# Squares of a head as 16 rows of the score product, in place of a shift row from a sum of squares

## What was changed

The shift row of the query stack and everything that made it go: the C products, `c_rows`, its scratch and its loads. GpSimd now makes `q_sq` in two passes (the fp32 square, then times -1/16384 as fp16), and these 16 rows of a head are stored and loaded as rows 48 to 63 of the key stack's and query stack's layout: the key stack has a constant in rows 32 to 47 (against the query's squares) and lo rows in 48 to 63; the score product contracts over 64 rows. The constant part of the shift becomes the bias of the exponential. In place of a check on the smallest shift, VectorE checks all softmax sums against a largest value in each `normalise`, and the result of it is collected at the end. Chunk 0 of the features (heads 0 to 7) is transposed, projected, split and stored for both halves of the tokens before chunk 1, in each batch; loads of a head group wait for its own chunk only. The split of `w_fc` on VectorE moves ahead of the last two q splits, and the wait for `wp_split` moves from ahead of the first score to the first sums.

```diff
-ROWS = 64 + 49
+ROWS = 64 + 64
-PREP = [(XT, k) for k in range(4)] + [(Q, k) for k in range(4)] + [(C, k) for k in range(2)]
+PREP = [(kind, 2 * chunk + half) for chunk in range(KD) for kind in (XT, Q) for half in range(NH)]
-PLAIN = [(XT, 2, 0, 0), (XT, 3, 1, 0), (Q, 0, 1, -1), (Q, 1, 3, 0), (Q, 2, 3, -1), (Q, 3, 5, 0), (C, 0, 5, -1), (C, 1, 7, 0)]
+PLAIN = [(XT, 2, 0, 0), (XT, 3, 1, 0), (Q, 0, 1, -1), (Q, 1, 3, 0), (Q, 2, 3, -1), (Q, 3, 5, 0)]
...
-            parts, base = q_scratch.rearrange("(i w) s e n -> w s e i n", w=2)[odd], BASES[odd]
-            return [(stack[base + row:base + row + DH, at, :], parts[part, :, at, :])
-                    for stack, order in ((key_stack, (0, 0, 1)), (query_stack, (0, 1, 0))) for row, part in zip((0, 16, 33), order)]
+            rows, base = q_scratch.rearrange("(i w) s e n -> w (s e) i n", w=2)[odd], BASES[odd]
+            return [(stack[base + to:base + to + size, at, :], rows[row:row + size, at, :])
+                    for stack, to, row, size in ((key_stack, 0, 0, DH), (key_stack, 16, 0, DH), (key_stack, 48, DH, DH),
+                                                 (query_stack, 0, 0, 3 * DH), (query_stack, 48, 0, DH))]
...
+                def store_q(b, chunk):
+                    here = slice(8 * chunk, 8 * chunk + 8)
+                    wait_apart(sp, s.qlo_set, b * 4 + (2 * chunk + 2))
...
                     for part, q in enumerate((q_hi, q_lo)):
-                        for k in range(KD):
-                            sp.dma_start(q_scratch[8 * k:8 * k + 8, part, :, :], q[:, k, :]).then_inc(s.q_out, 16)
-                    sp.wait_ge(s.c_set, b * 2 + 2)
-                    sp.dma_start(c_scratch, c_row[:, :]).then_inc(s.c_out, 16)
-                    wait_apart(sp, s.q_out, b * 64 + 64)
+                        sp.dma_start(q_scratch[here, part, :, :], q[:, chunk, :]).then_inc(s.q_out[chunk], 16)
+                    wait_apart(sp, s.sq_set, b * 4 + (2 * chunk + 2))
+                    sp.dma_start(q_scratch[here, 2, :, :], q_sq[:, chunk, :]).then_inc(s.q_out[chunk], 16)
...
-                store_q(0)
+                store_q(0, 0)
                 load_stack(0, 0, (0, 1) if exact else (0,))
+                store_q(0, 1)
                 load_x(1)
...
-                    else:
-                        pe.wait_ge(s.sq_set, b * 4 + (2 * k + 2))
-                        for chunk in range(KD):
-                            ins = nc.tensor.matmul(bank[0:H, :], head_sum[:, chunk, :], q_sq[:, chunk, k * HALF:(k + 1) * HALF],
-                                                   start=chunk == 0, stop=chunk == KD - 1)
...
+                            if unit == 0 and isinstance(b, int) and b == 0 and not exact:
+                                pe.wait_ge(wp_split, 3)
...
-                        return nc.tensor.matmul(bank, key_stack[base:base + 49, at, j * P:(j + 1) * P],
-                                                query_stack[base:base + 49, at, half * HALF:(half + 1) * HALF], start=True, stop=True)
+                        return nc.tensor.matmul(bank, key_stack[base:base + 64, at, j * P:(j + 1) * P],
+                                                query_stack[base:base + 64, at, half * HALF:(half + 1) * HALF], start=True, stop=True)
...
-                    if first and not exact:
-                        pe.wait_ge(wp_split, 3)
...
                             nc.scalar.activation(e[:, tile % NE, :, :], scores[tile % 2][:, :, :], ACT.Exp,
-                                                 scale=4.0 if exact else SCORE_SCALE).then_inc(s.exp_done, 1)
+                                                 bias=0.0 if exact else minus_shift[:, 0:1], scale=4.0 if exact else SCORE_SCALE) \
+                                .then_inc(s.exp_done, 1)
...
+                    if not exact:
+                        dve.wait_ge(s.ok_set, b * 8 + (unit + 1))
+                        nc.vector.scalar_tensor_tensor(sum_ok[:, :, :], acc_t[:, :, sums:sums + 1], SUMMAX, sum_ok[:, :, :],
+                                                       ALU.is_le, ALU.mult).then_inc(s.ok_set, 1)
...
+                def close_bounds():
+
+                    dve.wait_ge(s.ok_set, B * 8 + 1)
+                    dve.wait_ge(used_set, 13)
+                    nc.vector.tensor_reduce(all_ok[:, :], sum_ok[:, :, :].rearrange("p c a -> p (c a)"), AX.X, ALU.min).then_inc(last_used, 1)
+                    dve.wait_ge(last_used, 1)
+                    nc.vector.scalar_tensor_tensor(used_last[:, :], all_ok[:, :], 0.5, used_most[:, :], ALU.is_lt, ALU.add).then_inc(last_used, 1)
...
-                    if kind == C:
-                        dve.wait_ge(c_init, 1)
-                        c_rows(0, k, bank)
-                if not exact:
-                    split_lo(w_fc16, fc_stage, fc_split)
+                    if (kind, k) == (XT, 3) and not exact:
+                        split_lo(w_fc16, fc_stage, fc_split)
...
                 def square_q(b, k):
-                    chunk, half = k % 2, k // 2
+                    chunk, half = k // 2, k % 2
                     cols = slice(half * HALF, (half + 1) * HALF)
                     pool.wait_ge(s.qhi_set, b * 4 + (k + 1))
-                    wait(pool, s.pe_done[C], b * 2)
-                    nc.gpsimd.tensor_tensor(q_sq[:, chunk, cols], q_hi[:, chunk, cols], q_hi[:, chunk, cols], ALU.mult).then_inc(s.sq_set, 1)
+                    wait(pool, s.sq_set, b * 4 + k)
+                    nc.gpsimd.tensor_tensor(q_product[:, :], q_hi[:, chunk, cols], q_hi[:, chunk, cols], ALU.mult).then_inc(s.sq_link, 1)
+                    wait(pool, s.q_out[chunk], b * 48)
+                    wait_apart(pool, s.sq_link, b * 4 + (k + 1))
+                    nc.gpsimd.tensor_scalar(q_sq[:, chunk, cols], q_product[:, :], -1.0 / SQUARES, None, ALU.mult).then_inc(s.sq_set, 1)
```

More of the change, by code:

```diff
@@ L55 @@
 SCORE_SCALE = 4.0 / (QS * QS)
-TWO_CROW = 0x6C006C00
-CROW = 4096.0
+TWO_SQUARES = 0x74007400
+SQUARES = 16384.0
 SHIFT = 15.5
-R2MAX = 130.0
+SUMMAX = 1.0e36
+Q2MAX = 3.96
 XS = 1024.0
@@ L92, in spike_thresholds @@
     return found
-FC, Y, PROJ, XT, Q, C = "fc", "y", "proj", "xt", "q", "c"
-COUNT = {FC: KF * NH, Y: TT // 2, PROJ: TT // 2, XT: KD * NH, Q: KD * NH, C: NH}
-PREP = [(XT, k) for k in range(4)] + [(Q, k) for k in range(4)] + [(C, k) for k in range(2)]
+FC, Y, PROJ, XT, Q = "fc", "y", "proj", "xt", "q"
+COUNT = {FC: KF * NH, Y: TT // 2, PROJ: TT // 2, XT: KD * NH, Q: KD * NH}
+PREP = [(kind, 2 * chunk + half) for chunk in range(KD) for kind in (XT, Q) for half in range(NH)]
 TAIL = [(PROJ, k) for k in range(2, 4)]
-BANK = {FC: [k % KF % 3 for k in range(16)], Y: [1, 2, 1, 2], PROJ: [2, 0, 2, 0], XT: [0, 0, 2, 0], Q: [0, 2, 2, 1], C: [1, 0]}
+BANK = {FC: [k % KF % 3 for k in range(16)], Y: [1, 2, 1, 2], PROJ: [2, 0, 2, 0], XT: [0, 0, 2, 0], Q: [0, 2, 2, 1]}
 TERMS = ((0, 0), (0, 1), (1, 0))
@@ L107 @@
 COLUMNS = {FC: 2, Y: 1, PROJ: 1}
-PLAIN = [(XT, 2, 0, 0), (XT, 3, 1, 0), (Q, 0, 1, -1), (Q, 1, 3, 0), (Q, 2, 3, -1), (Q, 3, 5, 0), (C, 0, 5, -1), (C, 1, 7, 0)]
-def prep_groups(exact):
-    return [group for group in PREP if not (exact and group[0] == C)]
+PLAIN = [(XT, 2, 0, 0), (XT, 3, 1, 0), (Q, 0, 1, -1), (Q, 1, 3, 0), (Q, 2, 3, -1), (Q, 3, 5, 0)]
 def prep_bank(n):
@@ L201, in plan @@
         for kind, k, slot in whole:
-            if not (exact and kind == C):
-                slots[slot].append((1, kind, k, None, 0, True, True))
-                ends[(1, kind, k)] = slot + 0.98
+            slots[slot].append((1, kind, k, None, 0, True, True))
+            ends[(1, kind, k)] = slot + 0.98
     if exact:
@@ L227, in __init__ @@
         self.out_done = sem(f"{way}_out_done")
-        self.q_out = sem(f"{way}_q_out")
-        self.c_out = sem(f"{way}_c_out")
+        self.q_out = [sem(f"{way}_q_out{chunk}") for chunk in range(KD)]
         self.scored = sem(f"{way}_scored")
@@ L244, in __init__ @@
         self.qlo_set = sem(f"{way}_qlo_set")
-        self.c_set = sem(f"{way}_c_set")
-        self.min_set = sem(f"{way}_min_set")
+        self.ok_set = sem(f"{way}_ok_set")
         self.cnt_link = sem(f"{way}_cnt_link")
@@ L260, in __init__ @@
         self.h_set = sem(f"{way}_h_set")
+        self.sq_link = sem(f"{way}_sq_link")
         self.sq_set = sem(f"{way}_sq_set")
@@ L294, in build @@
         b_p = sb("b_p", [P, D], FP32)
-        const = sb("const", [P, P + KD * H], FP32)
-        ident = const[:, 0:P]
-        head_sum = sb("head_sum", [P, KD, H], BF16)
+        const = sb("const", [P, P], FP32)
+        ident = const[:, :]
+        minus_shift = sb("minus_shift", [P, 1], FP32)
         minus_half = sb("minus_half", [P, TT], FP32)
@@ L307, in build @@
         q_lo = sb("q_lo", [P, KD, N], FP16)
-        q_sq = sb("q_sq", [P, KD, N], BF16)
+        q_sq = sb("q_sq", [P, KD, N], FP16)
+        q_product = sb("q_product", [P, HALF], FP32)
         key_stack = sb("key_stack", [ROWS, H // 2, N], FP16)
```

(68 more changed lines are left out.)

59 lines of the change are left out of this document (23 added, 36 removed).

## The program it belongs to

```python
xn = _layernorm(x)                       # x: 16 x 1024 x 256
q = jnp.einsum('bnhd,hed->bnhe', xh, Wq) # 16 heads of 16
scores = jnp.einsum('bnhe,bmhe->bhnm', q, q) / NORM     # NORM = 1/4
attn = jax.nn.softmax(scores, axis=-1)
res = jnp.einsum('bhnm,bmhe->bnhe', attn, q)
s = res.reshape(B, N, D) @ Wp.T + bp
h = jnp.square(jax.nn.relu(jnp.einsum('bsd,fd->bsf', xn, W_fc)))
y = jnp.einsum('bsf,df->bsd', h, W_proj)
# five steps of mem = 0.9 * mem + y - reset; spikes are counted
out = x + s * _silu(spike_count / 5)
```

## Baseline

| what | measured |
|---|---|
| TensorE busy | 2409.4 us, 97% of the span |
| ScalarE, VectorE, GpSimd busy | 81%, 62%, 29% |
| TensorE on the chain that ended last | 94% of the span |
| mean granted TensorE clock | 0.993 |
| score product (L695), 49 rows, 512 columns | 4096 times, 382 ns each |
| feedforward product (L572), 64 rows, 512 columns | 3024 times, 377 ns each |
| loads of their weights (L695, L572) | 94 and 95 ns each |
| sum of squares (L649), 512 columns | 64 times, 19.4 us busy |
| exponential of a tile (L868) | 2048 times, 1025 ns each |
| square of q_hi on GpSimd (L1226) | 64 times, 1041 ns each |
| TensorE waited for ScalarE's exponentials | 16.1 us, 38 waits |

### One profiled run, no edit

How to read it: one execution, slowest core, us unless ns; L and a number is a source line. 1 busy time by engine, 2 the same in 40 slices (tenths; PEclk the granted TensorE clock), 3 DMA queues, 4 the chain that set the end, 5 groups by cost and what they waited for, 6 DMA issues and landing times.

```text
span 2478.1 us, 67896 instructions
## 1 busy us (share of the span) xinstructions
PE 2409.4 (97%) x25556; PEld 1007.1 (41%) x25556; DVE 1525.2 (62%) x2579; ACT 1998.7 (81%) x2123; POOL 728.3 (29%) x681
## 2 busy tenths in 40 slices
PE   6999999999999999999999999999999999999996
PEld 2434344443444434344343444434444343443343
DVE  7356665566555676565666655665566765656664
ACT  3878888888888888888888888888888888888785
POOL 5123322233322233222333222333222332223420
PEclk8999999999999999999999999999999999999999
DMA  5021120201203011030211202112020110302100
GB/s 144 11 61 45 37 86 19 75 32 53 69 19 88 33 46 61 27 96 19 58 48 39 84 19 74 32 56 68 18 88 35 46 61 26 97 19 59 65 19 27
DMA packets 61645, 127.60 MB, mean 51 GB/s; under 512 B 15889, under 2 KB 17170, under 8 KB 58898
## 3 DMA queue, kind: packets, MB, share of 16 engines
q1 hardware_dynamic: 61042, 122.86, 15.9%
q10 hardware_dynamic: 288, 0.39, 0.1%
HBM read 89.11 MB, written 34.08 MB: 50 GB/s over the span
## 4 chain that ended last, share of the span: by engine, by line
PE 94%; DVE 2%; ACT 2%; issue 1%; DMA 0%; ACTq 0%; SPq 0%; POOL 0%; DVEq 0%; POOLq 0%
PE acc L668 39%; PE scores L695 22%; PE aux L581 14%; PE aux L572 13%; PE aux L587 2%; PE aux L563 2%; ACT e L868 2%; PE aux L637 2%; PE aux L649 1%; DMA q_scratch<-q_lo 0%; DVE cnt L996 0%; DMA const<-consts 0%; DVE h_t L984 0%; DVE acc_t L1030 0%; DVE r L978 0%
## 5 line engine op out<-in xcount | busy, mean ns | idle before, releaser
L868 ACT ACTIVATE e<-scores 128x1024 f32<-128x1024 f32 x2048 | 1956.7, 1025 | 427.5 <-PE scores L695 424.7
L668 PE MATMUL acc<-e,v_ones 128*32 128x512 f32 (+1 forms) x10240 | 1015.5, 514 | 7.3 <-issue 4.1
L695 PE MATMUL scores<-query_stack,key_stack 49*128 49x512 f16 x4096 | 693.0, 382 | 20.4 <-ACT e L868 16.1
L1244 POOL TENSOR_TENSOR r_squared<-r 128x512 f32<-128x512 f32 x256 | 268.6, 1049 | 902.3 <-DVE r L978 883.8
L668 PEld LDWEIGHTS acc<-e,v_ones 128*32 128x32 f32 x10240 | 267.5, 109 | 476.8 <-issue 356.7
L572 PE MATMUL aux<-xn_t,w_fc 64*128 64x512 f16 x3024 | 452.2, 377 | 2.7 <-DVE y_sb L959 1.8
L581 PE MATMUL aux<-w_proj,h_t 64*128 64x256 f16 x6144 | 436.0, 269 | 0.0
L695 PEld LDWEIGHTS scores<-query_stack,key_stack 49*128 49x128 f16 x4096 | 157.9, 94 | 593.6 <-ACT e L868 513.4
L581 PEld LDWEIGHTS aux<-w_proj,h_t 64*128 64x128 f16 x6144 | 333.3, 94 | 98.9
L1247 POOL TENSOR_TENSOR h_t<-r_squared,h_t 128x512 f16<-128x512 f32 x256 | 308.9, 1207 | 37.3 <-POOL r_squared L1244 1.7
L1009 DVE STREAM_TRANSPOSE acc_t<-acc 128x512 f32<-128x512 f32 x128 | 91.4, 714 | 309.4 <-PE acc L668 307.2
(11 more groups left out here) (74 smaller groups left out, 1064.6 us busy)
## 6 DMA issues: line engine op xcount, KB each, us to landing
key_stack<-q_scratch SPq DMA_DIRECT2D x381, 64.0 KB
query_stack<-q_scratch SPq DMA_DIRECT2D x381, 64.0 KB
x_tok<-x SPq DMA_DIRECT2D x16, 1024.0 KB, 4.9
x_out<-x SPq DMA_DIRECT2D x32, 512.0 KB, 3.8
out<-x_out SPq DMA_DIRECT2D x31, 512.0 KB, 2.7
q_scratch<-q_hi SPq DMA_DIRECT2D x32, 256.0 KB
q_scratch<-q_lo SPq DMA_DIRECT2D x32, 256.0 KB
query_stack<-c_scratch SPq DMA_DIRECT2D x128, 4.0 KB
```

Of the source, the lines that this page charges most:

```text
L668: ins = nc.tensor.matmul(acc[STRIP * n:STRIP * (n + 1), cols], v_ones[:, j, G * g + n, :], e[:, tile, n % 2, cols], start=j == 0 and low = ...
L695: return nc.tensor.matmul(bank, key_stack[base:base + 49, at, j * P:(j + 1) * P], query_stack[base:base + 49, at, half * HALF:(half + 1) * ...
L868: nc.scalar.activation(e[:, tile % NE, :, :], scores[tile % 2][:, :, :], ACT.Exp, scale=4.0 if exact else SCORE_SCALE).then_inc(s.exp_done, 1)
L1244: nc.gpsimd.tensor_tensor(r_squared[:, :], tile, tile, ALU.mult).then_inc(s.rsq_set, 1)
```

## On the chip

Run time went up by 0.82%.

The changed kernel takes 2499.28 us (median of four runs, 2497.04 to 2500.83) against 2479.09 us of the kernel before (2477.62 to 2480.42): ratio 1.0082, interval 1.0069 to 1.0095. It is slower by 20.2 us, where 10 us less were forecast.

What follows compares the result with a forecast made beforehand. The prediction took TensorE as almost gapless in steady batches, paced by ScalarE's exponentials through two score buffers. It summed 2479.9 - 5 (batches) - 6 (start) + 0.5 (tail) to 2469.5, predicting 2469 us, 8 in 10 between 2458 and 2477.

Steps and rivals of the forecast that it cites:

- what ScalarE takes back of TensorE's gain: Four-tile turns: score tiles wait for exponentials, so of some 17 us only about 0.2 and 0.15 us a batch are left.
- all 17 us of TensorE's time back: Steady batches: if ScalarE holds TensorE less than reckoned, up to 17 us return and 2459 us is reached.
- GpSimd's second pass: Making the squares on GpSimd: about 1 us more per square, lying in its idle time.
- the doubled squares: Rival, steady batches: squares on GpSimd delay feedforward squares, VectorE, then TensorE by 1 us a batch; slower given 0.05.
- Steady gain from the sum-of-squares products: Steady batches: dropping two products per half batch saves 0.35 us a batch, 5 us over 15 batches.
- The taller score product: Score product on TensorE: 64 rows in place of 49 should cost nothing, 377 ns against 382 ns.
- The start: Before the first score: half of the features first, stores leaving near 23 us in place of 26.77; estimated 6 us earlier.
- strongest way to the other side: Whole kernel: GpSimd's doubled squares cost 1 us a batch and the start gains nothing, 2490 us; slower given 0.05.
- The end: Tail of the kernel: the overflow check adds some three small VectorE operations, 0.5 us.

## Afterwards

### Why the prediction was wrong

**The main cause.** The exponential took its shift from a column in SBUF, and so each of the 2048 exponentials took 1114 ns in place of 1025. The kernel before, measured again beside the runs told here, took 2478.1 us. With that operand alone added to it, as a column of zeros, it took 2510.7 us, 32.6 us more. In the new kernel the operand can be saved by adding the constant to the squares on GpSimd, for no further instruction; that took 2465.9 us, 12.2 us less than the kernel before and 33 us less than the changed kernel's 2499.3. This edit made GpSimd's pass faster as well, which is worth some 3 of the 33 us: with the faster pass and the operand kept the kernel took 2496.5 us. So the operand costs about 31 us, and the rest of the change gains some 9 to 12.

The Trainium skill states this price: "ScalarE: Activation LUTs", under "What ACT_TABLE_LOAD costs", says that each per-partition pointer operand adds about 93 ns to an activation. The trace agrees, with 89 ns.

**The step that failed: ScalarE was left out of the sum.** The prediction went through the exponential's durations in detail, to find what ScalarE takes back of TensorE's gain, and took all of them from the trace of the kernel before. The diff changed that very instruction: `bias=minus_shift[:, 0:1]` stood in it where no bias had stood. The forecast of 2469 us gave it no price, in the sum or as a rival. Two slips in the sums are small beside it: 2479.9 - 5 - 6 + 0.5 is 2469.4 and not 2469.5, and with all 17 us of TensorE's time back it is 2457.4 and not 2459.

**Why 89 ns count although ScalarE is idle for 276 us ahead of its exponentials.** That idle time lies mostly around TensorE's sums, once a turn. Inside a four-tile turn the third and the fourth score tile each wait until an exponential has freed their buffer, so two exponentials lie on TensorE's path. Six of the eight four-tile turns of a batch grew from 4.18 to 4.36 us, by twice 0.09. One, 4.82 us long, has only its third tile tight behind an exponential and grew by 0.09. The one that had lost a pair of sum-of-squares products grew by 0.03. Together they make 1.2 of the 1.5 us that a steady batch grew by. The prediction had found this very pacing and used it in one direction only.

**GpSimd: idle in the steady batches, not at the start.** The prediction put GpSimd's second pass into its idle time, at about 1 us a square, and its rival had the doubled squares hold TensorE back by 1 us a batch. The pass took 1.53 us in the mean, but with it cut to 0.62 us, and all else left, a steady batch took 151.95 us against 151.97. So that rival is not what happened. At the start the pass was on the path: one of them took 3.55 us, and the store of the squares, for which the first stack loads wait, left at 27.22 us. With the faster pass it left at 23.38 us, the first exponential came at 35.1 us in place of 38.1, and the first batch took 156.3 us in place of 158.9.

**Steady gain from the sum-of-squares products: right, slightly small.** The prediction said that of 17 us on TensorE only 5 would stay, 0.35 us a batch, since the exponentials set the pace in those turns. With these products cut to 16 columns in the old kernel, the kernel took 2472.3 us against 2478.1, and a batch 0.37 us less. In the new kernel without the bias operand a batch took 149.99 us against 150.46, so 0.47 less, of which 0.36 lie in the two turns that had held the products. Between the two kernels that have the operand, old and new, the gain is smaller, 152.25 against 151.97 us, and the longer exponentials cover it.

**The taller score product: right.** 64 rows took 383 ns and 49 rows 382, and with the 64 rows, the larger stores and loads kept and the bias operand gone the kernel was faster than before. "TensorE: Matmul & The Clock Gate" of the Trainium skill, in "LDWEIGHTS (loading the stationary operand)", says that a weight load goes by columns and not by rows; the trace agrees, with 93 ns at 64 rows and 94 ns at 49.

**The start: the head start came, and was given back.** The prediction reckoned with 6 us. The first exponential came 4.6 us earlier, but the first batch took 5.6 us more, 158.9 us against 153.3. That the start gains nothing was one half of the prediction's strongest way to the other side. The runs take this batch back step by step: 156.3 us with the faster GpSimd pass, 155.2 with the bias operand gone as well, and 152.8 with the second batch's x also loaded ahead of the second half's stores. Behind the last step is the order of the loads. Earlier stores and loads put the second half's stores and the next x on the DMA queues together: in the changed kernel x landed 14.0 us after its issue where it had taken 5.5, VectorE stood still for it for 5.0 us, and TensorE waited 2.7 us in all for the feedforward's splits in the turns that followed. With x ordered ahead (in the kernel without the bias operand) x landed in 6.8 us in place of 11.5, a wait of 2.21 us on TensorE went, and the kernel took 2464.0 against 2465.9 us, a difference within the noise. The granted clock is mixed into these steps. The changed kernel had half the clock (1.2 in place of 2.4 GHz) from 33.7 to 47.4 us, before and in its first turns; the kernel before had such stretches too (0.56 of full clock from 26.0 to 37.3 us, 0.54 from 44 to 50). How much of the loss is the clock's was not isolated.

**The end: 1.0 us and not 0.5.** From the end of the last exponential to the end of the program it took 22.0 us against 21.1. The check at the end is paid for on the queue more than on VectorE. From the timeline of the changed kernel:

```profile
2481.96 0.33 SPq L501 DMA_DIRECT2D bound_scratch<-used_last  x1
...
2488.86 0.26 SPq L503 DMA_DIRECT2D x_tok<-bound_scratch  x1
...
2489.17 1.55 SPq L546 DMA_DIRECT2D out<-x_out  x2
```

The store of 4 bytes from each of 128 partitions took 6.9 us to land, the queue waited for it, and the last output, whose first part was ready at 2488.04, was stored behind it. The kernel before had such a store too, but it left at 2379.6 us, 98 us ahead of the end, where nothing had to wait for it.

**What stays open.** Batch 14, the last but one, was 3.6 us longer than the mean of those ahead of it in the kernel before, with TensorE idle for 2.7 us at 2301 to 2304 us and no releaser in the trace. The old kernel with a bias operand had such a stop of 3.0 us, and that with the short sum-of-squares products one of 2.1. The changed kernel has 1.2 us of such idle time, just behind the start of its last batch. It moves such comparisons by 1 to 3 us and was not looked into. In the old kernel with the operand two turns of the last batch were 2.8 us longer together, at a lower granted clock, so its 32.6 us may overstate what the operand costs.

### What to carry to other kernels

When a diff touches an instruction that sets the pace, price each of its operands anew, before reckoning what the other engines gain; durations from the kernel before do not hold for it. An engine that is busy for 87% of the span can still set the pace inside a turn: look for the buffer waits of the fed engine, and count how many instructions of the feeder lie between them. An engine with idle time in the steady part, as GpSimd here, can be on the path at the start. In this kernel the constant of the activation was cheapest folded into an operation that runs 64 times and not 2048, and that could take it without a further instruction.

### What the runs showed of the hardware

- A bias read from SBUF made a 128x1024 exponential 88 to 89 ns longer than the 1025 ns without it, whether it held zeros (1113 ns) or a shift (1114 ns).
- On GpSimd, "times a constant" over 128x512 from fp32 to fp16 took 1526 ns in the mean and 1490 in the median, and "times a constant, plus 0.0" took 617. The form with the second operation was the faster one; why was not looked into.
- A DMA write of 128 times 4 bytes took 6.9 to 9.3 us to land in the seven kernels, where a 512 KB output takes 2.6 to 2.7 us in the median.
